# Two gated layers on one Trainium2 core: the routing input as one row, and the first rows' matmuls and side work in another order

## The chip, the cores and the metric

The kernel runs on one core of a Trainium2 chip. The metric is the device time of one execution in microseconds (us), lower is better; three executions are shown and their median counts. A profile of one further execution gives the busy time and the waits of each engine: TensorE (PE, with its weight loads as PEld), VectorE (DVE), ScalarE (ACT), GpSimd (POOL) and SyncE (SP).

## The reference

There are 8 rows of 256 positions and 128 features, in float32. Each row has 8 routing values in `cond_8`.

```python
x = x + L0(x, cond_8)     # expert = argmax(cond); down(silu(up(x) + bu) * (gate(x) + bg)) + bd
x = x + L1(x, cond_8)     # softmax(cond), top 2, weights normalised;
                          # sum of w_e * down_e(gelu(gate_e(x)) * up_e(x)), plus one shared MLP
```

In layer 0 the hidden width is 256, so an MLP has two chunks of 128. In layer 1 it is 512, so each of its three MLPs (shared, first expert, second expert) has four chunks. The experts' weights are picked by the routing values, so they can be fetched only once the index of the expert is known.

## The kernel before

**Layout.** Features lie on the partitions and the 256 positions of a row on the free axis, so every matmul is 128 x 128 weights against 128 x 256 moving values. Layer 0 of rows 0 and 1 is done with plain float32 matmuls, which the trace records as two instructions each. All other matmuls split weights and moving values in a rounded high part and the rest (`_hi`, `_lo`, type `fp32r`) and take three products: hi by hi, lo by hi, hi by lo (`product3`). ACT makes the high part of the weights by a cast (`round_*`), and POOL, in a few places DVE, makes the rest by a subtraction (`rest_*`).

**Order.** Each engine has its own program, written out by hand, and they meet at counting semaphores. An engine takes its instructions in that order. SP issues the loads: the routing values (`route_sb`), the same values spread over 128 partitions (`cond_sb`), the shared MLP's first piece, then, once DVE has found the experts (`routed`), row 0's layer 0 weights in two pieces (`w0_in_loaded` for biases, up and gate; `w0_loaded[0]` with the down weights too), row 1's in one (`w0_loaded[1]`), the shared MLP's second piece, and the first expert's first piece for row 0 (`w1_first_loaded`). ACT issues the load of rows 0 and 1 of x.

**The start on TensorE.** `keep_warm(12)` multiplies constants while the loads run. Then `up0_first(0)`, `gate0_first_rows(0)` (two chunks each), `down0_first(0)`, the same up and gate for row 1, and then layer 1 of row 0. Row 0's hidden chunk c needs `silu` on ACT of up chunk c and `product0` on DVE with gate chunk c; the down matmuls take the hidden chunks one by one (`h0_done`). `residual0(0)`, `round_x1(0)` and `rest_x1(0)` on DVE make the input of layer 1.

**Layer 1** has six steps a row (`layer1`), each a pair of chunks. TensorE works two steps ahead with gate and up (`up1`), then does the down product of the step (`down1`). In between lies layer 0 of the row two further on: `up0` after step 1, `down0` after step 5. Of POOL's results, `up1` needs the rest of its weights: `shared_split`, `w1_first_split`, `w1_split[k][0]`; `up0` needs `w0_lo_done`.

**The side work before the first step.** ACT: `round_shared(0)`, the Exp of the softmax, a table load by a dummy Silu, `silu(0)`, a table load by a dummy Gelu, `round_shared(1)`, `half_tanh(1)` (row 1 uses tanh for its sigmoid), `round_w1_first(0)`, `round_shared(2)`. DVE: routing, softmax weights, `product0(0)`, the residual, `rest_shared(1)`, `silu(1)`. POOL: `rest_shared(0)`, a wait for `shared_split[1]`, `sigmoid(1)`, `rest_w1_first(0)`, `rest_shared(2)`, `rest_w1_first(1)`, `rest_w0(2, 0)`, `rest_w1(2, 0)` and further rests without a pause. In step 0 of each later row POOL does `rest_w1` of the second expert's down weights and then `rest_w0` of the row two further on.

Of the kernel before, what the change touches and what calls it, by code (L numbers as in the profile page):

```python
# [66 lines left out]
WARM = 12  # L67
# [3 lines left out]
def program(nc, x_t, cond, w0_packed, w1_packed, shared_packed, out_t):  # L71
    ctx = ExitStack()
    with ctx:
# [10 lines left out]
        cond_sb = sb("cond_sb", [P, B, E])  # L84
# [56 lines left out]
        out0_ps = up0_ps  # L141

# [89 lines left out]
        cond_loaded = sem("cond_loaded")  # L232
        route_loaded = sem("route_loaded")
# [21 lines left out]
        def _(sp):  # L255
            sp.dma_start(route_sb[:, :], cond.rearrange("(b e) -> b e", e=E)).then_inc(route_loaded, 16)
            sp.dma_start(cond_sb[:, :, :].rearrange("p b e -> p (b e)"),
                         cond.partition_broadcast(P)).then_inc(cond_loaded, 16)
# [73 lines left out]
        def _(pool):  # L332
# [53 lines left out]
            def layer1(b, odd, first=False, with0=True, last=False, residual=True):  # L386

                pieces = b * len(W1_AT) + len(W1_AT) - 1
                for s in range(STEPS):
                    if first and s == 1:  # L390
                        rest_w1(*W1_AT[0][:2], pieces, 0)
                    elif s in W1_AT and not (first and s == 0):
                        k, n, ahead = W1_AT[s]
                        if not ahead or not last:
                            rest_w1(k, n, pieces + sorted(W1_AT).index(s), (odd + ahead) % 2)
                    if s in W0_AT and with0 and not (first and s == 0):
                        rest_w0(b + AHEAD, W0_AT[s])
                    if s == BIAS_AT and with0 and not first:
                        halve_bias(b + AHEAD)
                    if s == X_LO_AT and residual:  # L400
                        rest_x1(b + 1)
                    if s == SIGMOID_AT and with0 and not first:
                        sigmoid(b + AHEAD)
                    if s == X_AT and b + AHEAD + 1 < B:
                        rest_x(b + AHEAD + 1)
# [3 lines left out]
            pool.wait_ge(shared_split[1], 1)  # L409
# [14 lines left out]
        def _(act):  # L424
            act.dma_start(x[:, 0:AHEAD * S], x_piece(0)).then_inc(x_loaded[0], 16)
# [113 lines left out]
            round_shared(0)  # L539
            act.wait_ge(top_d_done, 1)  # L540
            nc.scalar.activation(top_e[:, :, :], top_d[:, :, :], ACT.Exp).then_inc(top_e_done, 1)
            act.wait_ge(zeroed, 1)
# [3 lines left out]
            round_shared(1)  # L546
            half_tanh(1)
            round_w1_first(0)
# [9 lines left out]
        def _(dve):  # L558
# [14 lines left out]
            dve.wait_ge(cond_loaded, 16)  # L573
            for b in range(B - 1):
                nc.vector.max(top_v[:, b, :], cond_sb[:, b, :])
            step(nc.vector.max(top_v[:, B - 1, :], cond_sb[:, B - 1, :]))
            nc.vector.tensor_tensor(top_d[:, :, :], top_v[:, :, :], top_v[:, :, 0:1].to_broadcast([P, B, E]),
                                    ALU.subtract).then_inc(top_d_done, 1)

            def rest_shared(n):  # L580
                lo, hi = SHARED_PIECES[n]
                dve.wait_ge(shared_hi_done[n], 1)
                nc.vector.tensor_tensor(w1_lo[0][:, lo:hi], w1_raw[0][0][:, lo:hi], w1_hi[0][:, lo:hi].bitcast(F32),
                                        ALU.subtract).then_inc(shared_split[n], 1)
# [101 lines left out]
            def layer1(b, odd, first=False, residual=True, with0=True, last=False):  # L686

                for s in range(STEPS):
                    if last and s == STEPS - 2:
                        rest_h(b * STEPS + s, s)  # L690
                        product(b * STEPS + s + 1, b, s + 1, HALF)
                    elif last and s == STEPS - 1:
                        rest_h(b * STEPS + s, s, HALF)
                    elif first and s in (0, SILU_AT):
                        rest_h(b * STEPS + s, s)
                        product(b * STEPS + s + 1, b, s + 1)
                    else:
                        if s < STEPS - 1:
                            product(b * STEPS + s + 1, b, s + 1)
                        else:  # L700
                            product((b + 1) * STEPS, b + 1, 0)
                        rest_h(b * STEPS + s, s)
                    if first and s == 0:
                        rest_x(AHEAD)
                    if s == 0 and not first:
                        residual1(b - 1)
                    if residual:
                        if s == (X_HI_AT if first else RESIDUAL_AT):
                            residual0(b + 1)
                    if first and s == TANH_AT:  # L710
                        sigmoid(AHEAD)
                        silu(AHEAD)
                    if with0:
                        if s == SILU_AT and not first:
                            silu(b + AHEAD)
                        if s == PRODUCT_AT:
                            product0(b + AHEAD)
                        if s == REST_AT:
                            rest_h0(b + AHEAD)
# [8 lines left out]
            rest_shared(1)  # L728
# [10 lines left out]
        def _(pe):  # L739
# [20 lines left out]
            def up0_first(b):  # L760

                pe.wait_ge(w0_loaded[b] if b else w0_in_loaded, 16)
                for c in range(C0):
                    cols = slice(UP0 + c * P, UP0 + (c + 1) * P)
                    last = nc.tensor.matmul(up0_at(b, c), raw0(b)[:, cols], row(x, b), start=True, stop=True)  # L765
                    if b == 0:
                        last.then_inc(up0_first_ready, 1)
                if b:
                    last.then_inc(up0_ready, 1)

            def gate0_first_rows(b):
                for c in range(C0):
                    cols = slice(GATE0 + c * P, GATE0 + (c + 1) * P)
                    last = nc.tensor.matmul(gate0_at(b, c), raw0(b)[:, cols], row(x, b), start=True, stop=True)  # L774
                    if b == 0:
                        last.then_inc(gate0_first, 1)
                if b:
                    last.then_inc(gate0_first, C0)

            def down0_first(b):  # L780

                pe.wait_ge(w0_loaded[b], 16)
                for c in range(C0):
                    pe.wait_ge(h0_done, b * C0 + c + 1)
                    cols = slice(DOWN0 + c * D, DOWN0 + (c + 1) * D)
                    last = nc.tensor.matmul(out0_at(b), raw0(b)[:, cols], chunk(h0_at(b), c),  # L786
                                            start=c == 0, stop=c == C0 - 1)
                last.then_inc(out0_ready, 1)
# [77 lines left out]
            def layer1(b, first=False, with0=True, last=False):  # L866

                for s in range(STEPS):
# [5 lines left out]
                    if first and s == 0:  # L874
                        down0_first(1)
# [12 lines left out]

            keep_warm(WARM)
            pe.wait_ge(x_loaded[0], 16)  # L890
            up0_first(0)
            gate0_first_rows(0)
            down0_first(0)
            up0_first(1)
            gate0_first_rows(1)
# [50 lines left out]
```

## Time and profile before

| what | value |
|---|---|
| three executions | 127.71, 128.10, 128.27 us; median 128.10 us |
| the profiled execution | 128.25 us, span in the profile 126.4 us |
| busy share of the span | PE 96%, PEld 92%, DVE 71%, ACT 80%, POOL 69% |
| matmul instructions | 1008, of them 12 on constants |
| moved by DMA | 18.85 MB, 149 GB/s over the span |
| chain that ended last | PE 91%, DMA 4%, DVE 1%, ACT 1% |

The profiled execution is 1.85 us longer than its span, which is what lies around the traced instructions. All sums are made inside the span. The records of matmuls have modelled ends, so the distance from start to start says more than a duration.

### The profile page before, as it was taken

What the parts mean: (1) busy time and instruction counts of PE and PEld (TensorE: products, weight loads), DVE (VectorE), ACT (ScalarE), POOL (GpSimd) and SP (SyncE); (2) the same over time, 40 slices, a digit from 0 to 9 for tenths busy, and PEclk for the clock granted to TensorE, in tenths of its full rate; (3) what the DMA queues carried; (4) which work ended last, traced back from release to release, by engine and by line L of the source; (5) the groups of instructions that cost most, each with busy time, mean ns of one, the idle gap of its engine ahead of it and who ended that gap; (6) DMA issues with size and microseconds to landing.
All of it is one profiled execution on the core that took longest, in us unless ns stands there. A gap on an engine that the chain in (4) does not pass through costs nothing.

```text
span 126.4 us, 2834 instructions
## 1 busy us (share of the span) xinstructions
PE 121.7 (96%) x1008; PEld 116.7 (92%) x1008; DVE 90.2 (71%) x176; ACT 100.5 (80%) x187; POOL 87.1 (69%) x76
## 2 busy tenths in 40 slices
PE   7969999999999999999999999999999999999991
PEld 2259999999999999999999999999999999999991
DVE  1375895997729974798739974698639975758591
ACT  4388999998679977998779977998769966985660
POOL 0121999999977995699587995699566971597000
PEclk9999999999999999999999999999999999999999
DMA  3789998495495029700783029300780010001001
GB/s 89 209 253 342 424 418 352 134 309 198 132 339 196 0 71 341 258 0 0 265 278 127 0 48 350 150 0 5 243 296 0 5 44 3 0 0 42 5 0 42
DMA packets 5934, 18.85 MB, mean 149 GB/s; under 512 B 800, under 2 KB 1952, under 8 KB 5920
## 3 DMA queue, kind: packets, MB, share of 16 engines
q1 hardware_dynamic: 5776, 18.41, 41.5%
q10 hardware_dynamic: 144, 0.26, 0.8%
q8 instruction: 8, 0.13, 0.5%
q14 instruction: 6, 0.05, 0.1%
HBM read 17.62 MB, written 1.05 MB: 148 GB/s over the span
## 4 chain that ended last, share of the span: by engine, by line
PE 91%; DMA 4%; DVE 1%; ACT 1%; SPq 1%; issue 1%; ACTq 0%
PE up_ps L742 11%; PE up_ps L746 11%; PE up_ps L743 11%; PE gate_ps L746 10%; PE gate_ps L742 10%; PE gate_ps L743 10%; PE out_ps L746 9%; PE out_ps L742 9%; PE out_ps L743 9%; DMA w_raw<-w 3%; PE up_ps L765 1%; DMA route_sb<-cond 1%; PE out_ps L786 1%; PE up_ps L786 1%; PE gate_ps L774 1%; ACT silu L460 1%
## 5 line engine op out<-in xcount | busy, mean ns | idle before, releaser
L351 POOL TENSOR_TENSOR w_lo<-w_raw,w_hi 128x512 fp32r<-128x512 f32 (+1 forms) x31 | 56.5, 1844 | 10.4 <-ACT w_hi L452 10.2
L663 DVE SCALAR_TENSOR_TENSOR up_ps<-gelu_h,mix,up_ps 128x512 f32<-128x512 f32 x31 | 23.4, 754 | 23.4 <-PE up_ps L746 22.4
L481 ACT ACTIVATE gelu_h<-gate_ps 128x512 f32<-128x512 f32 (+1 forms) x49 | 28.9, 592 | 10.3 <-PE gate_ps L746 10.1
L742 PE MATMUL up_ps<-x_hi,w_hi 128*128 128x256 f32 x107 | 29.6, 277 | 0.0
L743 PE MATMUL gate_ps<-x_hi,w_lo 128*128 128x256 f32 x107 | 29.5, 276 | 0.0
L746 PE MATMUL gate_ps<-x_lo,w_hi 128*128 128x256 f32 x107 | 29.5, 276 | 0.0
L742 PE MATMUL gate_ps<-x_hi,w_hi 128*128 128x256 f32 x107 | 29.5, 276 | 0.0
L743 PE MATMUL up_ps<-x_hi,w_lo 128*128 128x256 f32 x107 | 29.5, 276 | 0.0
L746 PE MATMUL up_ps<-x_lo,w_hi 128*128 128x256 f32 x107 | 29.5, 276 | 0.0
L679 DVE TENSOR_TENSOR h_lo<-up_ps,h_hi 128x512 fp32r<-128x512 f32 x42 | 28.7, 684 | 0.1
L452 ACT CAST w_hi<-w_raw 128x512 fp32r<-128x512 f32 (+1 forms) x31 | 26.0, 841 | 2.1 <-PE out_ps L746 2.1
L488 ACT CAST h_hi<-up_ps 128x512 fp32r<-128x512 f32 x42 | 24.5, 583 | 0.5 <-DVE up_ps L663 0.4
L746 PE MATMUL out_ps<-h_lo,w_hi 128*128 128x256 f32 x86 | 23.9, 278 | 0.0
L743 PE MATMUL out_ps<-h_hi,w_lo 128*128 128x256 f32 x86 | 23.7, 276 | 0.0
L742 PE MATMUL out_ps<-h_hi,w_hi 128*128 128x256 f32 x86 | 23.7, 276 | 0.0
L742 PEld LDWEIGHTS up_ps<-x_hi,w_hi 128*128 128x128 f32 x107 | 20.1, 188 | 0.1
L743 PEld LDWEIGHTS up_ps<-x_hi,w_lo 128*128 128x128 f32 x107 | 20.1, 188 | 0.0
L746 PEld LDWEIGHTS up_ps<-x_lo,w_hi 128*128 128x128 f32 x107 | 20.1, 188 | 0.0
L746 PEld LDWEIGHTS gate_ps<-x_lo,w_hi 128*128 128x128 f32 x107 | 20.1, 188 | 0.0
L742 PEld LDWEIGHTS gate_ps<-x_hi,w_hi 128*128 128x128 f32 x107 | 20.1, 188 | 0.0
L743 PEld LDWEIGHTS gate_ps<-x_hi,w_lo 128*128 128x128 f32 x107 | 20.1, 188 | 0.0
L746 PEld LDWEIGHTS out_ps<-h_lo,w_hi 128*128 128x128 f32 x86 | 16.1, 188 | 0.1
(100 smaller groups left out, 196.0 us busy)
## 6 DMA issues: line engine op xcount, KB each, us to landing
w_raw<-w SPq DMA_DIRECT2D x15, 768.0 KB, 4.8
w_raw<-w SPq DMA_DIRECT2D x7, 386.5 KB, 5.6
out_t<-x SPq DMA_DIRECT2D x8, 128.0 KB, 4.3
w_raw<-shared SPq DMA_DIRECT2D x3, 256.0 KB, 5.0
w_raw<-w SPq DMA_DIRECT2D x1, 512.0 KB, 6.4
x<-x_t SPq DMA_DIRECT2D x1, 512.0 KB, 7.9
w_raw<-w SPq DMA_DIRECT2D x1, 258.5 KB, 3.3
x<-x_t ACTq DMA_DIRECT2D x1, 256.0 KB, 2.8
```

Of the source, the lines that this page charges most:

```text
L351: nc.gpsimd.tensor_tensor(w1_lo[k][:, lo:hi], w1_raw[k][odd][:, lo:hi], w1_hi[k][:, lo:hi].bitcast(F32), ALU.subtract).then_inc(w1_split[k ...
L452: nc.scalar.copy(w1_hi[k][:, lo:hi], w1_raw[k][odd][:, lo:hi]).then_inc(w1_hi_done, 1)
L460: nc.scalar.activation(chunk(silu0[b], c), up0_at(b, c), ACT.Silu, bias=bias0(b, c)).then_inc(silu0_first, 1)
L481: nc.scalar.activation(gelu_h[s % H_RING][:, cols], gate1_ps[s % GATE_RING][:, cols], ACT.Gelu_apprx_tanh).then_inc(gelu_done, 1)
L488: nc.scalar.copy(h_hi[slot(n)][:, cols], h_at(s, parts)[:, cols]).then_inc(h_hi_done, 1)
L663: ins = nc.vector.scalar_tensor_tensor(h_at(s, parts)[:, cols], gelu_h[r][:, cols], mix[:, bass.ds(b * TOP_K + k - 1, 1)], up, ALU.mult, A ...
L679: nc.vector.tensor_tensor(h_lo[r][:, cols], h_at(s, parts)[:, cols], h_hi[r][:, cols].bitcast(F32), ALU.subtract).then_inc(h_lo_done, 1)
L742: nc.tensor.matmul(out, w_hi, m_hi, start=start, stop=False)
L743: nc.tensor.matmul(out, w_lo, m_hi, start=False, stop=False)
L746: return nc.tensor.matmul(out, w_hi, m_lo, start=False, stop=stop)
L765: last = nc.tensor.matmul(up0_at(b, c), raw0(b)[:, cols], row(x, b), start=True, stop=True)
L786: last = nc.tensor.matmul(out0_at(b), raw0(b)[:, cols], chunk(h0_at(b), c), start=c == 0, stop=c == C0 - 1)
```

## The change

The routing values are loaded as one row of 64 by ACT, and TensorE spreads them over the partitions by a matmul with ones into a bank of PSUM (`cond_ps`), between 4 and 7 matmuls on constants where there were 12. DVE's maxima read PSUM. ACT does the Exp before `round_shared(0)`, and `round_w1_first(0)` before `half_tanh(1)`. POOL does `rest_shared(1)` in place of DVE, and in each later row `rest_w0` comes before `rest_w1` of step 0. DVE does `rest_x(2)` one step later, after `residual0(1)`, and `silu(2)` in step 3 in place of 2. On TensorE row 0's matmuls go up 0, gate 0, up 1, gate 1; then down chunk 0, row 1's up chunk 0, down chunk 1, row 1's up chunk 1, row 1's gate.

```diff
-WARM = 12
+WARM_BEFORE, WARM = 4, 7
@@ SP and ACT, loads
-            sp.dma_start(cond_sb[:, :, :].rearrange("p b e -> p (b e)"),
-                         cond.partition_broadcast(P)).then_inc(cond_loaded, 16)
+            act.dma_start(cond_row[:, :], cond.rearrange("(o n) -> o n", o=1)).then_inc(cond_loaded, 16)
             act.dma_start(x[:, 0:AHEAD * S], x_piece(0)).then_inc(x_loaded[0], 16)
@@ POOL, layer1
                     if first and s == 1:
                         rest_w1(*W1_AT[0][:2], pieces, 0)
-                    elif s in W1_AT and not (first and s == 0):
+                    if s in W0_AT and with0 and not (first and s == 0):
+                        rest_w0(b + AHEAD, W0_AT[s])
+                    if s in W1_AT and not (first and s < 2):
                         k, n, ahead = W1_AT[s]
...
-                    if s in W0_AT and with0 and not (first and s == 0):
-                        rest_w0(b + AHEAD, W0_AT[s])
@@ POOL, start
             halve_bias(1)
-            pool.wait_ge(shared_split[1], 1)
+            rest_shared(1)
             sigmoid(1)
@@ ACT, start
-            round_shared(0)
             act.wait_ge(top_d_done, 1)
             nc.scalar.activation(top_e[:, :, :], top_d[:, :, :], ACT.Exp).then_inc(top_e_done, 1)
+            round_shared(0)
...
             round_shared(1)
+            round_w1_first(0)
             half_tanh(1)
-            round_w1_first(0)
@@ DVE, start and layer1
-            dve.wait_ge(cond_loaded, 16)
+            dve.wait_ge(cond_spread, 1)
             for b in range(B - 1):
-                nc.vector.max(top_v[:, b, :], cond_sb[:, b, :])
+                nc.vector.max(top_v[:, b, :], cond_ps[:, b * E:(b + 1) * E])
...
-                    if first and s == 0:
-                        rest_x(AHEAD)
...
+                    if first and s == X_HI_AT:
+                        rest_x(AHEAD)
                     if first and s == TANH_AT:
                         sigmoid(AHEAD)
-                        silu(AHEAD)
                     if with0:
-                        if s == SILU_AT and not first:
+                        if s == SILU_AT:
                             silu(b + AHEAD)
...
-            rest_shared(1)
             silu(1)
@@ PE, first rows
+            def in0_first_row():
+
+                pe.wait_ge(w0_in_loaded, 16)
                 for c in range(C0):
+                    for at, bank_at, ready in ((UP0, up0_at, up0_first_ready), (GATE0, gate0_at, gate0_first)):
+                        cols = slice(at + c * P, at + (c + 1) * P)
+                        nc.tensor.matmul(bank_at(0, c), raw0(0)[:, cols], row(x, 0), start=True, stop=True
+                                         ).then_inc(ready, 1)
+            def up0_second_row(c):
+
+                pe.wait_ge(w0_loaded[1], 16)
+                cols = slice(UP0 + c * P, UP0 + (c + 1) * P)
+                return nc.tensor.matmul(up0_at(1, c), raw0(1)[:, cols], row(x, 1), start=True, stop=True)
...
+            def spread_cond():
+
+                pe.wait_ge(cond_loaded, 16)
+                nc.tensor.matmul(cond_ps[:, 0:B * E], nc.const_aps.tensor(1.0, (1, P), F32), cond_row[:, :],
+                                 start=True, stop=True).then_inc(cond_spread, 1)
+
+            keep_warm(WARM_BEFORE)
+            spread_cond()
             keep_warm(WARM)
             pe.wait_ge(x_loaded[0], 16)
-            up0_first(0)
-            gate0_first_rows(0)
-            down0_first(0)
-            up0_first(1)
-            gate0_first_rows(1)
+            in0_first_row()
+            pe.wait_ge(w0_loaded[0], 16)
+            down0_first(0, 0)
+            up0_second_row(0)
+            down0_first(0, 1)
+            up0_second_row(1).then_inc(up0_ready, 1)
+            gate0_second_row()
```

## Rows read from the trace of the kernel before

**Rows 1.** The page: span, busy time and share of the engines.

```profile
span 126.4 us, 2834 instructions
PE 121.7 (96%) x1008; PEld 116.7 (92%) x1008; DVE 90.2 (71%) x176; ACT 100.5 (80%) x187; POOL 87.1 (69%) x76
```

**Rows 2.** Timeline of PE to 12 us: start, us, line, out<-in, count [idle before].

```profile
0.76 5.28 PE L887 MATMUL out_ps<-const-bfloat16-1.0 128*128 128x512 bf16 x12 [0.76 <-PEq L939]
6.96 0.67 PE L765 MATMUL up_ps<-x,w_raw 128*128 128x256 f32 x2 [0.92 <-DMA w_raw<-w]
7.47 0.59 PE L765 MATMUL gate_ps<-x,w_raw 128*128 128x256 f32 x2
...
9.25 1.10 PE L786 MATMUL out_ps<-h_first,w_raw 128*128 128x256 f32 x4 [0.32 <-DVE h_first L631]
10.19 1.03 PE L765 MATMUL up_ps<-x,w_raw 128*128 128x256 f32 x4
```

**Rows 3.** The chain that ended last: start us, us, what.

```profile
3.49 3.34 DMA w_raw<-w
...
34.12 0.32 PE up_ps L742
```

**Rows 4.** Timeline of ACT and DVE, 7.7 to 12.2 us.

```profile
7.74 0.47 ACT L460 ACTIVATE silu<-up_ps,w_raw 128x256 f32<-128x256 f32 x1 [0.32 <-PE up_ps L765]
...
8.62 0.48 DVE L631 SCALAR_TENSOR_TENSOR h_first<-gate_ps,w_raw,silu 128x256 f32<-128x256 f32 x1 [0.43 <-ACT silu L460]
...
10.54 0.62 ACT L536 CAST w_hi<-w_raw 128x512 fp32r<-128x512 f32 x1 [0.45 <-DMA w_raw<-shared]
...
11.31 0.84 ACT L468 ACTIVATE tanh<-up_ps,half_bup 128x256 f32<-128x256 f32 x2
```

**Rows 5.** DMA issues to 7 us: out<-in, queue, count, KB, us from issue to landing.

```profile
w_raw<-w SPq DMA_DIRECT2D x1, 386.5 KB, 4.5
w_raw<-w SPq DMA_DIRECT2D x1, 258.5 KB, 3.3
x<-x_t ACTq DMA_DIRECT2D x1, 256.0 KB, 2.8
w_raw<-w SPq DMA_DIRECT2D x1, 256.0 KB, 5.1
...
cond_sb<-cond SPq DMA_DIRECT2D x1, 32.0 KB, 3.3
```

**Rows 6.** Timeline of SP's queue: two of these issues.

```profile
5.16 0.34 SPq L277 DMA_DIRECT2D w_raw<-w  x1
...
6.15 0.33 SPq L297 DMA_DIRECT2D w_raw<-w  x1
```

**Rows 7.** Stretches: us, busy of PE, PEld, DVE, ACT, POOL; PEclk, DMA share, GB/s.

```profile
3.00:4.00 1.00, 1.00 (x4) 0.29 (x2) 0.00 (x0) 0.00 (x0) 0.00 (x0) 1.00 0.47 147
...
7.00:8.00 1.00, 1.00 (x5) 0.90 (x6) 0.84 (x5) 0.67 (x3) 0.09 (x1) 1.00 0.94 280
```

**Rows 8.** Timeline of POOL, 12 to 34 us.

```profile
12.35 0.63 POOL L378 TENSOR_SCALAR sigmoid<-tanh 128x512 f32<-128x512 f32 x1 [2.45 <-DVE w_lo L583]
12.93 1.31 POOL L357 TENSOR_TENSOR w_lo<-w_raw,w_hi 128x512 fp32r<-128x512 f32 x1
...
18.30 5.12 POOL L351 TENSOR_TENSOR w_lo<-w_raw,w_hi 128x1024 fp32r<-128x1024 f32 x3
...
32.70 1.29 POOL L339 TENSOR_TENSOR w_lo<-w_raw,w_hi 128x512 fp32r<-128x512 f32 x1
```

**Rows 9.** POOL's line 351 to 25 us: count, ns of the shortest, median, longest.

```profile
L351 POOL TENSOR_TENSOR w_lo<-w_raw,w_hi x3: 1301/1491/2422, 18.3 to 21.9; 128x512 fp32r<-128x512 f32 x2, 128x1024 fp32r<-128x1024 f32 x1
```

**Rows 10.** POOL alone over a stretch: us, busy, PEclk, DMA share, GB/s.

```profile
12.35:35.70 23.35, 23.26 (x20) 1.00 0.76 286
```

**Rows 11.** Timeline of PE where gate weights of the second expert come first.

```profile
20.99 0.28 PE L742 MATMUL gate_ps<-x_hi,w_hi 128*128 128x256 f32 x1
21.11 0.28 PE L743 MATMUL gate_ps<-x_hi,w_lo 128*128 128x256 f32 x1
```

More of the change, by code:

```diff
@@ L81, in sem @@
             return ctx.enter_context(nc.semaphore(name))
-        cond_sb = sb("cond_sb", [P, B, E])
+        cond_row = sb("cond_row", [1, B * E])
         top_v = sb("top_v", [P, B, E])
@@ L141, in program @@
         out0_ps = up0_ps
+        cond_ps = gate1_ps[1]
         def loaded(b, odd):
@@ L232, in program @@
         cond_loaded = sem("cond_loaded")
+        cond_spread = sem("cond_spread")
         route_loaded = sem("route_loaded")
@@ L570, in step @@
                 dve.wait_ge(route_step, steps[0])
-            dve.wait_ge(cond_loaded, 16)
+            dve.wait_ge(cond_spread, 1)
             for b in range(B - 1):
-                nc.vector.max(top_v[:, b, :], cond_sb[:, b, :])
-            step(nc.vector.max(top_v[:, B - 1, :], cond_sb[:, B - 1, :]))
+                nc.vector.max(top_v[:, b, :], cond_ps[:, b * E:(b + 1) * E])
+            step(nc.vector.max(top_v[:, B - 1, :], cond_ps[:, (B - 1) * E:B * E]))
             nc.vector.tensor_tensor(top_d[:, :, :], top_v[:, :, :], top_v[:, :, 0:1].to_broadcast([P, B, E]),
                                     ALU.subtract).then_inc(top_d_done, 1)
[L580 to L584, printed above, removed]
             def softmax_sum():
@@ L758, in product3_pair @@
                     product3(chunk(bank, 1), w_hi[:, cols], w_lo[:, cols], m_hi, m_lo, True, True).then_inc(ready, 1)
-            def up0_first(b):
-                pe.wait_ge(w0_loaded[b] if b else w0_in_loaded, 16)
+            def in0_first_row():
+                pe.wait_ge(w0_in_loaded, 16)
                 for c in range(C0):
[L764 to L769, printed above, removed]
@@ L771, in gate0_first_rows @@
-            def gate0_first_rows(b):
+                    for at, bank_at, ready in ((UP0, up0_at, up0_first_ready), (GATE0, gate0_at, gate0_first)):
[6 more added lines that the diff above has]
+                return nc.tensor.matmul(up0_at(1, c), raw0(1)[:, cols], row(x, 1), start=True, stop=True)
@@ L772, in gate0_first_rows, with gate0_second_row @@
+            def gate0_second_row():
                 for c in range(C0):
                     cols = slice(GATE0 + c * P, GATE0 + (c + 1) * P)
[L774 to L788, printed above, removed]
+                    last = nc.tensor.matmul(gate0_at(1, c), raw0(1)[:, cols], row(x, 1), start=True, stop=True)
+                last.then_inc(gate0_first, C0)
@@ L790, in up0, with down0_first @@
+            def down0_first(b, c):
+                pe.wait_ge(h0_done, b * C0 + c + 1)
+                cols = slice(DOWN0 + c * D, DOWN0 + (c + 1) * D)
+                ins = nc.tensor.matmul(out0_at(b), raw0(b)[:, cols], chunk(h0_at(b), c), start=c == 0, stop=c == C0 - 1)
+                if c == C0 - 1:
+                    ins.then_inc(out0_ready, 1)
             def up0(b):
@@ L874, in layer1 @@
                     if first and s == 0:
-                        down0_first(1)
+                        down0_first(1, 0)
+                        down0_first(1, 1)
                     down1(b * STEPS + s, b, s, first, HALF if last and s == STEPS - 1 else 1)
```

## The prediction

> **What bounds the kernel now.** I read the page first: PE is busy for 121.7 of the 126.4 us of the span [rows 1]. An order can then give back only the start, the end, and holes between matmuls. So next I read the chain that ended last. It begins with the loads, reaches PE at 6.96 us and stays there almost to the end, in pieces of 0.11 us, which is the distance from one split matmul to the next [rows 11]. One piece stands out: 0.32 us at 34.12 us, about 0.20 us too long [rows 3]. The reader is to see two things there: PE has one hole in its steady part, and all else that the change can win is before 12 us.
>
> The timeline of PE shows the start. Twelve matmuls on constants run from 0.76 to 6.04 us. PE idles 0.92 us until row 0's weights are in, begins at 6.96, goes on at 0.43 to 0.5 us a chunk, idles 0.32 us before the down product at 9.25, and begins row 1 at 10.19 [rows 2]. Row 1's up and gate are four chunks; with the 0.43 us of a float32 chunk they end at 10.19 + 4 x 0.43 = 11.91 us. There layer 1 begins. Call that point U. From U on it is all work, so before any other wait the change is worth what it moves U.
>
> Then POOL, since the change gives it more to do. It is busy 23.26 of 23.35 us between 12.35 and 35.70 [rows 10]: for this stretch POOL has no slack, and whatever makes its first instruction there late makes all of them late. Who waits for it? The hole at 34.12 is `up0(3)`; it needs `rest_w0(3, 0)`, which POOL ends at 32.70 + 1.29 = 33.99 us [rows 3, 8]. Likewise `up1` of the second expert starts on PE at 20.99 us and needs `rest_w1(2, 0)`, which ends at 18.30 + 2.42 = 20.72 [rows 8, 9, 11]. From POOL's end to PE's start the hole shows 34.12 - 33.99 = 0.13 in the chain's times, and 0.17 if the matmul is put where its successors say. I take 0.17, so here PE has 20.99 - 20.72 - 0.17 = 0.10 us of slack over POOL. PE can't run more than 0.10 us ahead of its old times at this place unless POOL does too. This is the main reason why I expect little.
>
> **The change part by part.**
>
> Routing as one row. Removed: a load of 32 KB in pieces of 256 B with 3.3 us to landing [rows 5] and its issue on SP. SP's later loads of experts wait for `routed`, so they are not issued earlier; only the shared MLP's first piece is, by some 0.4 us. Added: a small load ahead of x on ACT's queue (x then lands some 0.4 us later, hidden, for PE wants it only at 6.96), a matmul, and DVE's maxima from PSUM. The spread matmul has 64 columns; nothing shown is so small, so I bound it by nothing below and by a float32 chunk of 256 columns, 0.43 us, above, and take 0.2. The warm-up is then 11 x 0.43 + 0.2 = 4.9 us in place of 12 x 0.43 = 5.2: PE idles some 0.2 us more before 6.96, under the wait for weights. DVE's softmax starts about 1.5 us earlier; DVE had idled 0.43 us before `h_first` [rows 4], so this isn't on the path, but covers the earlier `product0` below. If its PSUM reads were twice as slow they would still be covered.
>
> Does the removed load bring the weights in sooner? Between 3 and 4 us the 16 DMA engines are busy 0.47 and move 147 GB/s, while from 7 to 8 us they are busy 0.94 and move 280 [rows 7]. The early stretch is poor use of the engines, and the broadcast is what is pending in it. Bounds: from nothing (the queue waits for latency, not work) to 0.54 us, the difference between the 3.34 us of row 0's weights and the 2.8 us in which the equally large load of x lands [rows 3, 5]. I take 0.3 us for all later landings, nearer the lower half, since the small load leaves but its issue partners stay.
>
> By the Trainium skill (DMA: Bandwidth & Descriptors, "Specifications") pieces below 512 B do not move at line rate; the low GB/s of that stretch agrees. The same page ("Issuing engines are not separate DMA queues") says that putting the small load on ACT's queue in place of SP's saves only the issue; by that rule alone the weights would come no earlier than the removed 128 pieces allow, which is the lower bound again.
>
> Row 0 by chunks. Gate chunk 0 ends one chunk (0.43 us) earlier. Hidden chunk 0 then starts on DVE when silu chunk 0 is done: 7.74 + 0.47 + 0.04 = 8.25 in place of 8.62 [rows 4]. PE's down chunk 0 can start 8.25 + 0.48 + 0.15 = 8.88 us, 0.37 earlier than 9.25. Silu chunk 1 comes 0.43 us later, hidden chunk 1 ends near 9.61, and the down chunk 1 could start at 9.75; row 1's up chunk 0 covers that, 9.31 to 9.75, if row 1's weights are there. So U could be 8.88 + 0.07 + 6 x 0.43 = 11.53, 0.38 earlier.
>
> They aren't there. Row 1's weights are issued at 5.16 and take 4.5 us: 9.66 [rows 5, 6]. Before, nobody asked for them until 10.19. Now `up0_second_row(0)` asks at 9.31, starts at 9.66 + 0.13 = 9.79, and down chunk 1, the residual and all that follows stand behind it. From its start to U are 0.07 + 5 x 0.43 = 2.22 us and thus U = 12.01, 0.10 later than before. With landings 0.3 us earlier U = 11.71, 0.20 earlier. The ends for U are thus a loss of 0.10 and a gain of 0.38.
>
> Side work before layer 1. On ACT `half_tanh(1)` now stands behind `round_w1_first(0)`, whose load is issued at 6.15 and takes 5.1 us: 11.25 [rows 5, 6]. A cast takes 0.62 us and the next instruction of ACT starts some 0.1 before it ends, so tanh ends at 11.25 + 0.02 + 0.52 + 0.84 = 12.63 in place of 12.15 [rows 4]. On POOL `rest_shared(1)` starts after ACT's cast (11.16, [rows 4]) and takes about 1.3, as each such piece on POOL does [rows 8]: 12.50, where DVE's had released `sigmoid(1)` just before 12.35. `sigmoid(1)` needs both: 12.66 in place of 12.35 [rows 8]. So with unchanged landings POOL's full stretch begins 0.31 us late; with landings 0.3 us earlier it is 12.36, no change, and with 0.5 us some 0.2 early. What DVE saves, nobody waits for: its chain to the first hidden pair goes through `sigmoid(1)`.
>
> What is late next: `rest_w1_first(0)` ends 14.24 + the same shift, PE wants it at U + 2.74 = 14.65 in the old count, so 0.24 of slack, wider than the 0.10 at 20.99. There the net is: PE's gain is min(gain of U, 0.10 - POOL's shift). For landings 0.3 earlier: min(0.20, 0.09) = 0.09 gained. For unchanged ones: 0.21 lost.
>
> POOL's `rest_w0` ahead of `rest_w1`. `rest_w0(3, 0)` ends one instruction earlier, 1.29 us before 33.99, and the hole of 0.20 us at 34.12 goes. `rest_w1(2, 1)` ends 1.29 later, near 34.0; `down1` of the second expert in that row wants it at about 39 us. ACT has cast the w0 part by then, so POOL doesn't wait there. In later rows POOL has pauses of over a microsecond in which both orders fit. SP's reload of that buffer waits for the later `rest_w1`, 1.3 us later, for weights used a row on. All at nothing.
>
> `rest_x(2)` and `silu(2)` later: `x_first_lo` is wanted by `up0(2)` at 19.6 us, counted in matmul spacings from U, and would come near 18.9; `silu(2)` moves one step behind work that PE wants sooner. Nothing, in either direction; if `rest_x(2)` were late, by at most its own 0.5 us.
>
> **The sum:** 0.09 + 0.20 = 0.29 us gained: 126.4 - 0.3 = 126.1 of span, 127.95 us for such an execution. The profiled one lies 0.15 above the median, so 127.8 us for the median of some runs. What a measurement of this kernel tells from no change is 0.5%, 0.64 us; my forecast is thus "no change that can be told".
>
> **The rivals.**
>
> Nothing gained, 128.1 us. The landings stay; PE loses 0.21 by 21 us and gets back 0.20 at 34. For it: the small load may not be what held the queue. Against it: the poor use from 3 to 4 us. 16%.
>
> All landings half a microsecond earlier or more. Then PE starts at 6.46, POOL's stretch 0.2 to 0.34 us earlier, and the gain is 0.3 to 0.44 there plus 0.20: 127.6 to 127.45, and lower if row 1's weights come earlier still. For it: x takes 2.8 us for the same bytes. Against: row 0's weights still share with the shared MLP. 20%.
>
> Slower: the clock. The twelve warm-up matmuls have 512 columns at 0.43 us apart, which is the lower level of 1.2 GHz, although PEclk reads 1.00 there [rows 2, 7]; from 6.96 on float32 records are 0.215 us apart, the 2.4 GHz level. What had been going before the rise was unbroken work. Now there is a wait for `cond_loaded` after the fourth and a shorter warm-up. If the rise comes after the first work, each float32 chunk of row 0 costs 0.43 more; from two chunks on (0.86 - 0.29 = 0.57) it is slower, and with six it is 128.1 + 2.6 - 0.3 = 130.4. I take four, 129.5. For it: 0.2 to 0.3 us less work, a later gap. Against: the row of 64 values should land at 2.1 as `route_sb` does, before the four end at 2.47. 8%.
>
> The Trainium skill (TensorE: Matmul & The Clock Gate, Part 1) says that the slow clock is the default and that sustained activity releases it, and that the point varies from run to run. The spacings agree.
>
> **The numbers.** Forecast 56%, with its own range of 127.5 to 128.2. To 20% the case of half a microsecond, half of which passes 0.5%; with 10 in 100 for what I have not seen in the forecast's favour that makes faster 0.20. Slower 0.08, same 0.72. The range of 127.2 to 128.5 takes in all but the clock and a part of the fastest.
>
> **What the profile after would show.** The spread matmul near 2.5 us and top_v maxima near 3. Row 0's first matmul at 6.5 to 6.96. Down chunk 0 about 1.9 us after it, then a wait of PE for DMA before row 1's up chunk 0: the step that I am surest of. `sigmoid(1)` on POOL between 12.1 and 12.7. A short hole on PE before 20.99's matmul if U gained over 0.1. No long piece near 34 us. I am wrong if POOL's stretch begins before 12.0, if row 0's records are 0.43 apart, or if loads of a later row come late because of SP.

## The result: 1.85% slower, and the profile after

The changed kernel takes 130.34 us (median of four: 129.91, 130.28, 130.40, 130.83) against 127.99 us of the kernel before beside it; the ratio is 1.0185 with a 95% interval of 1.0141 to 1.0228. The forecast was 127.8 us with a range of 127.2 to 128.5. A gain of 0.3 us was forecast and a loss of 2.35 came. The ratios here and below leave out executions more than 1.5% above the fastest of the same kernel, while the medians take in all.

The page after, to be laid beside [rows 1]. PE is as full as before, in a longer span.

```profile
span 128.5 us, 2835 instructions
PE 123.1 (96%) x1009; PEld 117.9 (92%) x1009; DVE 92.9 (72%) x175; ACT 100.8 (78%) x187; POOL 88.5 (69%) x77
```

PE's timeline, start, duration, then idle before and releaser. It answers to [rows 2, 3].

```profile
6.44 0.67 PE L759 MATMUL up_ps<-x,w_raw 128*128 128x256 f32 x2 [0.25 <-DMA w_raw<-w]
...
8.47 0.67 PE L778 MATMUL out_ps<-h_first,w_raw 128*128 128x256 f32 x2
8.97 0.59 PE L766 MATMUL up_ps<-x,w_raw 128*128 128x256 f32 x2
...
10.94 0.47 PE L745 MATMUL gate_ps<-x_hi,w_hi 128*128 128x256 f32 x1
...
11.49 0.28 PE L746 MATMUL up_ps<-x_hi,w_lo 128*128 128x256 f32 x1
12.32 0.38 PE L749 MATMUL gate_ps<-x_lo,w_hi 128*128 128x256 f32 x1 [0.56 <-DVE x_lo L647]
...
19.57 0.28 PE L739 MATMUL out_ps<-h_lo,w_hi 128*128 128x256 f32 x1
21.02 0.35 PE L735 MATMUL up_ps<-x_hi,w_hi 128*128 128x256 f32 x1 [1.18 <-issue]
...
28.13 0.35 PE L735 MATMUL out_ps<-h_hi,w_hi 128*128 128x256 f32 x1
28.32 0.28 PE L736 MATMUL out_ps<-h_hi,w_lo 128*128 128x256 f32 x1
```

The start went better than forecast: row 0's weights landed at 6.30 us, down chunk 0 at 8.47, layer 1 with its record at 10.94 in place of 11.72, 0.78 us ahead. Then come two holes that the kernel before hasn't: 0.83 us from one start to the next at 12.32, and 1.45 us at 21.02, where about 0.11 is normal. At both places PE needs a rest of x (`x_lo`). For the first the profile names it as what ended the wait; the second it puts down to "issue", and there it is read from the times, 20.93 for the end of `x_lo` and 21.02 for PE's start. Here are the two DVE instructions that make them, and what POOL does meanwhile.

```profile
10.56 0.29 DVE L643 CAST x_hi<-x 128x256 fp32r<-128x256 f32 x1
...
10.88 1.38 DVE L647 TENSOR_TENSOR x_lo<-x,x_hi 128x256 fp32r<-128x256 f32 x1
...
18.37 2.56 DVE L667 TENSOR_TENSOR x_lo<-x,x_hi 128x256 fp32r<-128x256 f32 x1
```

```profile
10.59 1.40 POOL L345 TENSOR_TENSOR w_lo<-w_raw,w_hi 128x512 fp32r<-128x512 f32 x1 [1.48 <-ACT w_hi L537]
...
18.26 5.05 POOL L351 TENSOR_TENSOR w_lo<-w_raw,w_hi 128x1024 fp32r<-128x1024 f32 x3 [0.28 <-ACT w_hi L453]
```

In the kernel before the same two took 0.43 and 0.54 us:

```profile
11.23 0.43 DVE L652 TENSOR_TENSOR x_lo<-x,x_hi 128x256 fp32r<-128x256 f32 x1
...
16.48 0.54 DVE L672 TENSOR_TENSOR x_lo<-x,x_hi 128x256 fp32r<-128x256 f32 x1
```

Now each ends 0.27 to 0.29 us after POOL's running instruction: 12.26 behind 11.99, and 20.93 behind 20.64, the end of the first of the three (2.38 us). This looks like an instruction that is held until POOL's ends, and not like one that is slowed; the runs below test it.

The third part of the loss is in no wait. The stretches of PE after (first fence) and before (second) show it in the count of matmuls in 4 us; the granted clock is 1.00 in both.

```profile
29.00:33.00 4.00, 4.00 (x36) 1.00 0.31 122
...
37.00:41.00 4.00, 4.00 (x36) 1.00 0.78 285
41.00:45.00 4.00, 4.00 (x36) 1.00 0.00 1
```

```profile
29.00:33.00 4.00, 4.00 (x38) 1.00 0.27 103
...
37.00:41.00 4.00, 4.00 (x38) 1.00 0.63 225
41.00:45.00 4.00, 4.00 (x38) 1.00 0.00 1
```

Averaged over many starts the spacing after is 0.1177 us from the hole at 21 until 46 us, but for a stretch near 27 to 28 us, and 0.1133 from then on; before, it is 0.1133 nearly throughout.

From start to start, the last matmul comes at 125.59 in place of 123.42, 2.17 us later. That is -0.78 (start) + 0.83 (first hole) + 1.42 (second hole with the matmul behind it) + 0.08 (28.13) - 0.20 (the hole at 34 us is gone) and what is left, 0.82, for the wide spacing. Counted from its own side that is some 195 matmuls at 0.0044 us more, 0.86 us.

### The profile page after: what moved, and what is told of

It reads as the page before. It is cut to its first block, busy times and chain, and to the rows that moved or that the text cites. A ratio compares the mean times of both kernels' runs of the same rounds, so it can differ in the third digit from the quotient of the medians.

```text
span 128.5 us, 2835 instructions
## 1 busy us (share of the span) xinstructions
PE 123.1 (96%) x1009; PEld 117.9 (92%) x1009; DVE 92.9 (72%) x175; ACT 100.8 (78%) x187; POOL 88.5 (69%) x77
## 4 chain that ended last, share of the span: by engine, by line
PE 90%; DMA 3%; DVE 2%; issue 1%; SPq 1%
PE up_ps L735 11%; PE up_ps L739 11%; PE up_ps L736 11%; PE gate_ps L739 10%; PE gate_ps L736 10%; PE gate_ps L735 9%; PE out_ps L739 9%; PE out_ps L735 9%; PE out_ps L736 9%; DMA w_raw<-w 2%; DVE x_lo L647 1%; DMA route_sb<-cond 1%; PE out_ps L778 1%; PE up_ps L759 1%; PE up_ps L778 1%
## 5 line engine op out<-in xcount | busy, mean ns | idle before, releaser
L351 POOL TENSOR_TENSOR w_lo<-w_raw,w_hi 128x512 fp32r<-128x512 f32 (+1 forms) x31 | 56.4, 1846 | 10.9 <-ACT w_hi L453 10.8
L339 POOL TENSOR_TENSOR w_lo<-w_raw,w_hi 128x512 fp32r<-128x512 f32 (+1 forms) x12 | 12.3, 1026 | 8.2 <-ACT w_hi L444 8.2
```

The lines of the kernel that those rows point to most:

```text
L339: nc.gpsimd.tensor_tensor(w0_lo[:, cols], raw0(b)[:, lo:hi], w0_hi[:, cols].bitcast(F32), ALU.subtract).then_inc(w0_lo_done, 1)
L351: nc.gpsimd.tensor_tensor(w1_lo[k][:, lo:hi], w1_raw[k][odd][:, lo:hi], w1_hi[k][:, lo:hi].bitcast(F32), ALU.subtract).then_inc(w1_split[k ...
```

## The experiments

Times below are medians, and ratios are to the kernel before beside them. "After" is the changed kernel.

**One step back: `rest_x(2)`**

```diff
--- after
+                    if first and s == 0:
+                        rest_x(AHEAD)
-                    if first and s == X_HI_AT:
-                        rest_x(AHEAD)
```

> The changed kernel with rest_x(2) on DVE back in step 0. Theory A (DVE's subtraction of two SBUF operands is held until POOL's running instruction ends): started near 16.5 us it meets the end of a POOL instruction and takes 0.4 to 0.8 us, so PE's hole of 1.45 us at 21.02 us is gone; the hole at 12.32 us stays. The matmul spacing of 0.1177 us between 21 and 47 us goes too if it hangs on that hole. Time 127.9 us, ratio to the kernel before 0.995 to 1.005; with the wide spacing left, 128.7. Rival B (the hole comes from the place behind residual0 or from silu(2) one step later, not from POOL): silu(2) is still late, some hole of 0.5 us or more stays before 21 us, 129.3 us or more.

Measured: 129.37 us, ten executions in two clusters, five from 128.46 to 128.73 and five from 130.01 to 130.79. The ratio of 1.0033 (0.9986 to 1.008) leaves out the three longest, which are as much this kernel's as the others; the medians of all are 0.97% apart. The profile is of an execution of 130.01 us, from the upper cluster. The hole of 1.45 us is gone, but on DVE first the cast and then both subtractions are held.

```profile
10.59 1.34 DVE L643 CAST x_hi<-x 128x256 fp32r<-128x256 f32 x1
11.97 0.71 DVE L647 TENSOR_TENSOR x_lo<-x,x_hi 128x256 fp32r<-128x256 f32 x1
...
16.96 1.23 DVE L667 TENSOR_TENSOR x_lo<-x,x_hi 128x256 fp32r<-128x256 f32 x1
```

```profile
10.52 1.27 POOL L345 TENSOR_TENSOR w_lo<-w_raw,w_hi 128x512 fp32r<-128x512 f32 x1 [1.37 <-ACT w_hi L537]
...
16.63 1.28 POOL L339 TENSOR_TENSOR w_lo<-w_raw,w_hi 128x512 fp32r<-128x512 f32 x1
```

POOL began 0.07 us ahead of the cast here, and 0.03 us behind it in the profile of after. The first to start goes through; in after the cast cost POOL 0.14 us (1.40 against 1.26). `rest_x(2)` began at 16.96, half a microsecond later than in the kernel before, so it met the next POOL instruction and waited for that one's end. The expected 127.9 was a miss, even for the lower cluster: the place in the program doesn't fix who is first. That this order is what makes the two clusters fits the one profile, but isn't shown, as none is from the lower cluster.

**One step back: `rest_shared(1)` on DVE**

```diff
--- after
@@ POOL
-            rest_shared(1)
+            pool.wait_ge(shared_split[1], 1)
@@ DVE
             rest_x1(0)
+            rest_shared(1)
             silu(1)
```

> The changed kernel with rest_shared(1) back on DVE and POOL waiting for it. Theory A: rest_x1(0) takes 0.43 us in place of 1.38 and PE's hole of 0.83 us at 12.32 us is gone, but DVE's rest_x(2) is still released only when POOL's 1024 wide subtraction ends near 20.7 us, so PE begins up0(2) at 21.0 us as before and nothing is gained: 130.2 us, ratio to the changed kernel within 0.3%. Rival B (the two holes are independent losses that add): 0.7 us faster than the changed kernel, 129.6 us.

Measured: 129.31 us, ratio 1.0111 (1.006 to 1.0162). `rest_x1(0)` is back at 0.43 us and the first hole gone. The second is there, 1.60 us, and ends at 20.62 with POOL's instruction. I had expected it to end at the same time as in after; POOL, though, began its 1024 wide piece 0.42 us earlier (17.84 against 18.26). So theory A missed, and the one microsecond gained is more than rival B's 0.7. In the profiles it is 1.11 us at the last matmul: 0.41 from the earlier end of the second hole, and 0.70 from there on, where this profile has no wide spacing.

**Both back**

> The changed kernel with both DVE steps where they were: rest_x(2) in step 0 and rest_shared(1) on DVE. Theory A: both holes are gone and what remains are the gains: earlier landings, and no hole at 34 us. 127.5 us, ratio to the kernel before 0.993 to 0.999, held back by POOL's stretch from 12.2 us. Rival B: a loss stays of 1 us or more, from the table loads, the PSUM reads or the queue order, 129 us.

Measured: 128.18 us, ratio 1.0016 (0.9983 to 1.0049). These two steps account for 1.7 of the 1.85%. The gain that theory A expected (0.993 to 0.999) isn't there: the profile has losses of 0.1 to 0.3 us at 14, 20.8 and 26.4 us.

**The kernel before with `rest_x(2)` late, nothing else**

```diff
--- before
-                    if first and s == 0:
-                        rest_x(AHEAD)
+                    if first and s == X_HI_AT:
+                        rest_x(AHEAD)
```

> The kernel before with one part alone: rest_x(2) one step later, behind residual0(1). Theory A: DVE's rest_x(2) starts at 18.6 us under POOL's 1024 wide subtraction of 18.30 to 20.72 us and ends 0.26 us after it, near 20.95; PE waits from 19.7 to 21.1 us. 129.4 us, or 130.0 if the wide matmul spacing of the changed kernel comes with the hole. Ratio 1.011 to 1.017. Rival B (the place alone is harmless): it takes 0.5 us, ends at 19.1 and nothing changes, ratio 0.998 to 1.002.

Measured: 129.09 us, ratio 1.0077 (1.0043 to 1.0111), slower by less than theory A's 1.1% and clearly not rival B's nothing. The profile has the hole in full, 1.47 us, with the same instruction held:

```profile
17.90 2.56 DVE L672 TENSOR_TENSOR x_lo<-x,x_hi 128x256 fp32r<-128x256 f32 x1
```

It costs about 1.0 us and not 1.4, and part of the difference is seen: with PE this late POOL is in time at 34 us, so the hole of 0.20 us there is gone. The wide spacing didn't follow. This is `rest_x(2)` by itself: its place alone makes the kernel before slower.

**POOL's piece in halves**

```diff
--- after
-            rest_w1(2, 0, 1, 0)
+            pool.wait_ge(w1_hi_done, 1)
+            for lo in (0, DOWN1 // 2):
+                cols = slice(lo, lo + DOWN1 // 2)
+                ins = nc.gpsimd.tensor_tensor(w1_lo[2][:, cols], w1_raw[2][0][:, cols], ...)
+            ins.then_inc(w1_split[2][0], 1)
```

> The changed kernel with POOL's first rest_w1(2, 0), 1024 wide, in two instructions of 512. Theory A (DVE is held until the running POOL instruction ends, not by POOL's work as such): rest_x(2) starts near 18.37 us as before, POOL's first half ends near 19.5 us, rest_x(2) ends 0.27 us later, 19.8, in place of 20.93; PE's hole at 21.02 us shrinks from 1.34 to 0.2 to 0.4 us and the time falls by 0.9 to 1.1 us, 129.3 us. Rival B (something else ends the wait): hole and time as in the changed kernel, 130.3 us.

Measured: 129.63 us, ratio 1.0128 (1.0074 to 1.0181). POOL does the same work, and DVE is let go half way:

```profile
18.43 1.46 DVE L672 TENSOR_TENSOR x_lo<-x,x_hi 128x256 fp32r<-128x256 f32 x1
```

```profile
18.32 2.72 POOL L419 TENSOR_TENSOR w_lo<-w_raw,w_hi 128x512 fp32r<-128x512 f32 x2 [0.36 <-ACT w_hi L458]
```

The first half ends at 19.61 and DVE's instruction at 19.89, within 0.1 us of what was worked out, and the hole on PE is 0.28 in place of 1.45 us. Between the two profiles the last matmul comes 1.04 us earlier, as expected; between the medians of four the time fell by 0.7, less than the 0.9. Why the medians fell by less isn't shown; a wide spacing from 12.5 to 17 us, which the profile of after doesn't have, cost this one 0.14 us.

**One SBUF operand against two.** In both, `rest_x(2)` stands where after has it and also releases `x1_done`. In the first it reads PSUM for one operand.

```diff
--- after
-                nc.vector.tensor_tensor(row(x_lo, b), row(x, b), row(x_hi, b).bitcast(F32),
-                                        ALU.subtract).then_inc(x_first_lo, 1)
+                nc.vector.tensor_tensor(row(x_lo, b), out0_at(1), row(x_hi, b).bitcast(F32),
+                                        ALU.subtract).then_inc(x1_done, 1)
```

> The changed kernel, with rest_x(2) at its new place, reading row 1's down product in PSUM in place of x in SBUF (so that x_lo of row 2 holds wrong values) and releasing x1_done itself. One operand in SBUF in place of two, all else alike. Theory A: it takes 0.4 to 0.5 us under the same POOL instruction, x_lo is there near 18.9 us and PE has no hole before up0(2). Rival B (any work of DVE at that place is slowed): 2.5 us as in the changed kernel.

> The match to the run with one SBUF operand: the same semaphores, but rest_x(2) reads x and x_hi, both in SBUF. Theory A: 2.3 to 2.6 us, ends 0.26 us after POOL's 1024 wide instruction, PE has a hole of 1.3 us or more before up0(2); ACT, which waits for x1_done behind it, is late too, so the hole can be 2 us. Rival B: as the run with one operand.

Measured, one execution each: 128.91 us with one, 130.93 us with two. In the second the cast of `x_hi` was held as well (1.39 us), so the two times say less than the two instructions. Each runs under a POOL instruction of 1024 columns, the first of those below it, that began 0.11 or 0.12 us before:

```profile
18.43 0.41 DVE L669 TENSOR_TENSOR x_lo<-up_ps,x_hi 128x256 fp32r<-128x256 f32 x1
```

```profile
18.32 5.12 POOL L351 TENSOR_TENSOR w_lo<-w_raw,w_hi 128x1024 fp32r<-128x1024 f32 x3 [0.33 <-ACT w_hi L453]
```

```profile
18.99 2.54 DVE L669 TENSOR_TENSOR x_lo<-x,x_hi 128x256 fp32r<-128x256 f32 x1
```

```profile
18.87 3.80 POOL L351 TENSOR_TENSOR w_lo<-w_raw,w_hi 128x1024 fp32r<-128x1024 f32 x2 [0.78 <-ACT w_hi L453]
```

PE has no hole before `up0(2)` in the first, 1.50 us in the second. With the halves this settles it for `rest_x(2)`: what is held is a subtraction of DVE that reads two operands in SBUF, and it is held until POOL's running subtraction ends. The Trainium skill states it as a rule (SBUF — State Buffer, "Who interferes with whom"): DVE's second read path is shared with GpSimd and is a lock for the whole instruction, taken by whoever starts first; an instruction of DVE with at most one SBUF input, outside its two-port modes, doesn't meet it. The runs agree on the two operands, on the one, and on the whole length of the hold. The cast of `x_hi` has one input and was still held or holding; by the rule it would be in a two-port mode, which no trace here names.

**One more read from the other place**

```diff
--- after
-APART = (0, 3, 11, 23, 35)
+APART = (0, 3, 7, 11, 23, 35)
```

> The changed kernel with one more step, number 7 (row 1, step 1, near 34 us), whose hidden chunks lie in the buffer set apart next to the weights. In the changed kernel the matmuls are 0.1177 us apart from the hole at 21 us until step 11, the next that uses this buffer, near 46 us, and 0.1133 after it. Theory C (a hole can leave PE in a slower pace, and reading the moving values from the other place ends it): the wide spacing ends near 36 us, and the time falls by 10 us / 0.1177 x 0.0044 = 0.37 us, 129.9 us. Rival D (the wide spacing is tied to time or to the DMA traffic of that stretch): it goes on to 46 us, 130.3 us.

Measured: 130.13 us, ratio 1.0174 (1.0139 to 1.0208). By times alone this is no difference from after. The one profile speaks for theory C: the spacing, wide again from 28 us, goes from 0.118 to 0.113 near 35 us and stays there, while in after it stays wide past 41 us under about the same DMA traffic. (From 21 to 27 us it isn't wide here, though the hole at 21 is there with 1.38 us.)

```profile
29.00:33.00 4.00, 4.00 (x37) 1.00 0.36 133
33.00:37.00 4.00, 4.00 (x37) 1.00 0.89 245
37.00:41.00 4.00, 4.00 (x38) 1.00 0.76 284
```

A wide spacing is also seen from 12.4 to 17 us, between the first hole and step 0, which reads the same buffer. So it mostly follows a hole of PE, and it ends at the next step whose moving values lie in the buffer set apart. What starts it, and what in PE changes pace, isn't shown.

**The row of routing values alone**

```diff
--- before
-            sp.dma_start(cond_sb[:, :, :]..., cond.partition_broadcast(P)).then_inc(cond_loaded, 16)
+            act.dma_start(cond_row[:, :], ...).then_inc(cond_loaded, 16)
@@ PE
-            keep_warm(WARM)
+            keep_warm(WARM_BEFORE)
+            spread_cond()
+            keep_warm(WARM)
```

> The kernel before with the routing values as one row, the spread matmul, and 4 and 7 warm-up matmuls; nothing else. What is asked is what the removed broadcast is worth. By the trace row 0's weights landed 2.78 us after their issue in the changed kernel and 3.34 in the one before, and row 1's near 8.9 in place of 9.66. Theory A (the gain at the start is stopped by POOL's full stretch): the first matmul on weights at 6.4 to 6.5 us, layer 1 starts 0.4 us earlier, but no more than 0.1 to 0.4 us of it is left at the end: 127.7 to 127.9 us, ratio 0.997 to 0.999. Rival (the early landings are the chip's, not the change's): no difference, ratio 0.999 to 1.001.

Measured: 128.06 us, ratio 0.9996 (0.9958 to 1.0035). No gain can be told. PE's first matmul on weights is at 6.60 us, but the run of before with `rest_x(2)` late, with its broadcast in place, had it at 6.54. From issue to landing row 0's weights took 2.93 us here, and with the broadcast 3.34, 2.92 and 2.74 us in three profiles, so the 6.96 of [rows 2] isn't the broadcast's price.

**All three DVE steps back**

> The changed kernel with rest_shared(1) on DVE, rest_x(2) in step 0 and silu(2) in step 2 as before; what is left is the row of routing values, the chunk order, ACT's two moves and POOL's order. Theory C (the run with two of them back still had a hole of 0.37 us at 26.4 us, because silu(2) stands ahead of product and rest_h in step 3): this hole goes, and with it the executions in which a wide spacing follows it: 127.6 us, ratio to the kernel before 0.994 to 0.998, and a narrower spread. Rival: silu(2) is hidden, 128.2 us as with two back.

Measured: 128.38 us, ratio 1.0029 (0.9999 to 1.0058): a miss. The hole at 26 us is gone, as forecast, yet nothing is gained. The profile, of an execution of 128.65 us, shows a loss of its own, the wait that the prediction called the surest:

```profile
9.96 0.70 PE L774 MATMUL up_ps<-x,w_raw 128*128 128x256 f32 x2 [0.62 <-DMA w_raw<-w]
```

**`silu(2)` alone back in step 2**

```diff
--- after
                     if first and s == TANH_AT:
                         sigmoid(AHEAD)
+                        silu(AHEAD)
-                        if s == SILU_AT:
+                        if s == SILU_AT and not first:
```

> The changed kernel with silu(2) alone back in step 2. Both long DVE instructions stay. Theory C: the hole at 28.1 us is gone, so the spacing of 0.118 us that the hole at 21 us leaves ends with step 3, which reads the buffer set apart near 26.7 us, and doesn't come back: 0.16 + 0.0045 x 155 = 0.9 us less than the changed kernel, 129.4 us. Rival (silu(2) off the path): 130.3 us and wide spacing until 46 us.

Measured: 130.47 us, ratio 1.0196 (1.0158 to 1.0233): the time doesn't fall. In the profile the hole at 28 us is gone and the spacing is 0.1135 from 28 us on, as expected, but the cast of `x_hi` is held (1.24 us), and layer 1's second matmul starts at 12.14 in place of 11.25. From the end of the hole at 21 us to the last matmul this profile is 0.69 us shorter than that of after; the late start takes it back. With four executions the worth of this step in the median stays open.

**POOL's order alone**

```diff
--- before
-                    elif s in W1_AT and not (first and s == 0):
+                    if s in W0_AT and with0 and not (first and s == 0):
+                        rest_w0(b + AHEAD, W0_AT[s])
+                    if s in W1_AT and not (first and s < 2):
```

> The kernel before with POOL's rest_w0 ahead of rest_w1 in the later rows, nothing else. Theory A: the hole of 0.2 us at 34.1 us goes, nothing else changes, 127.8 us, ratio 0.997 to 0.999. Rival (the later rest_w1 delays a reload or down1): 128.1 us or more.

Measured: 127.87 us, ratio 0.9975 (0.9952 to 0.9999), the size forecast. Its profile caught an execution of 129.3 us in which TensorE's clock fell back: the last warm-up matmuls were 0.22 us apart, the level of 2.4 GHz; then came 1.87 us without a matmul, and from 8 to 10 us 0.50 was granted and row 0's chunks were 0.86 us apart, the level of 1.2 GHz.

```profile
6.92 0.83 PE L765 MATMUL up_ps<-x,w_raw 128*128 128x256 f32 x2 [1.87 <-DMA w_raw<-w]
7.54 1.06 PE L765 MATMUL gate_ps<-x,w_raw 128*128 128x256 f32 x2
8.40 1.06 PE L774 MATMUL gate_ps<-x,w_raw 128*128 128x256 f32 x2
```

That is near the prediction's slow rival and its 129.5 us, but in a kernel with the long warm-up, and by a clock that fell again and not by one that rose late. It isn't what made after slow, whose row 0 chunks are 0.43 us apart and whose granted clock is 1.00 throughout.

**Two parts together, and a third.** The routing row with POOL's order on the kernel before; then also row 0's up and gate by chunks, with its down product whole.

> The kernel before with two parts of the change: the row of routing values with its warm-up, and POOL's rest_w0 ahead of rest_w1. No DVE step moved, no change of PE's order, ACT's order as before. Theory A: POOL's full stretch starts at 12.0 in place of 12.35 us and the hole at 34 us is gone, both kept to the end: 127.6 us, ratio 0.995 to 0.998. Rival: the early landing of this run is worth nothing, as in the run with the row alone, and it equals POOL's order alone: 127.9 us.

> As the run with these two parts, and row 0's up and gate by chunks, but its down product whole before row 1's up. Theory A (POOL's full stretch sets the pace until 26 us, so an earlier start of PE is lost to it): layer 1 starts 0.2 to 0.4 us earlier, a short wait for POOL near 14 or 21 us takes it back, and the time is that of the other run within 0.1 us. Rival: PE's earlier start is kept, another 0.3 us faster, 127.3 us.

Measured: 127.72 us, ratio 0.9959 (0.994 to 0.9979), and 127.66 us, ratio 0.9966 (0.9935 to 0.9996). The first is faster than the kernel before and than the changed one; whether it beats POOL's order alone can't be told. The second is no further gain that can be told, and its profile says why: from the first matmul on weights to layer 1 it takes 4.76 us (6.31 to 11.07), as in the first (6.47 to 11.23) and in the kernel before. What up and gate by chunks win is lost again in the down product done whole, so theory A's earlier start of layer 1 wasn't there to be tested, nor was its wait at 14 or 21 us. The slowest execution of the first (128.86 us) was the one profiled, and its `rest_x(2)` is held too, in its old place: it starts at 16.53 and takes 1.41 us, under a POOL instruction that began at 16.37.

## Why the prediction was wrong, step by step

The two steps that failed are the third and the fourth below: two moves of work on DVE and POOL that the sum put at nothing. The signs of being wrong that the prediction named for POOL's stretch and the clock didn't come (12.16 us; chunks 0.43 us apart).

- **That PE's work leaves only the start and holes to win:** right for where gains can come from; what the change could lose it left out. Layer 1 began 0.78 us earlier, beyond the bound of 0.38: 0.52 of it because all weights landed half a microsecond or more before [rows 5], 0.26 by the order of the matmuls (4.50 in place of 4.76 us from the first one to layer 1). The 0.52 can't be put down to the removed broadcast, as the run with the row alone shows.
- **Row 1's weights stop the mixed order of PE:** seen in size once, 0.62 us in the run with all DVE steps back; in the profile of after the weights were in by 8.9 us and PE went on. Right as a mechanism, wrong as the likely case.
- **`rest_shared(1)` on POOL, "DVE saves, nobody waits for it":** the step that failed first. I looked at when POOL's stretch would begin, and not at what DVE does while POOL works. `round_x1(0)` and `rest_x1(0)` stand just there. `rest_x1(0)` took 1.38 us in place of 0.43, and PE lost 0.83 us at 12.32; with the step back this hole is gone. That `sigmoid(1)` and POOL's stretch begin no later was right (12.16).
- **`rest_x(2)` later: "nothing, in either direction; if late, by at most its own 0.5 us":** the step that failed most. Moved from the end of a 512 wide POOL instruction under the start of a 1024 wide one it took 2.56 us, and the hole with what follows is 1.42 us. Three runs pin it: the same move in the kernel before (1.0 us slower), halves of POOL's piece, and one SBUF operand. The wide spacing behind the holes, 0.82 us, is a loss that no term of the sum had.
- **`silu(2)` later at nothing:** every profile of a changed kernel with it in step 3, eight with after, has a start to start of 0.17 to 0.71 us at 26 to 29 us, and the two with it back in step 2 have none. Its price in the median wasn't separated; the pair of profiles of after and of `silu(2)` alone back differs by 0.69 us behind the hole at 21 us, nearly all of it the wide spacing that comes back at 28 us in after.
- **POOL's order takes away the hole at 34 us, 0.20 us:** right in that the hole is gone. The medians differ by 0.16 us (127.87 against 128.03), and the interval of the ratio reaches from nothing to 0.6 us.
- **POOL sets how far PE may run ahead:** seen, and small. With both steps back PE starts a gate product at 14.15 us, 0.06 after POOL ends its rest, and loses 0.18 us there and 0.1 near 20.8. Where POOL's stretch began as much earlier as PE, nothing was lost: in the run with the row alone layer 1 and POOL's stretch are both 0.37 us ahead, and so is the last matmul. No run changes this wait alone.
- **The rivals:** none was it. The landings half a microsecond earlier came, as one rival had them, but what they brought was lost in the holes. The trace of before had the evidence on DVE and POOL. While POOL's first subtraction ran from 5.83 to 7.09 us, a DVE product of two SBUF operands of 16 columns took 0.69 us, and its like half a microsecond after POOL's end took 0.17:

```profile
6.43 0.69 DVE L593 TENSOR_TENSOR rw<-top_e,row_b 128x16 f32<-128x16 f32 x1
...
7.60 0.17 DVE L600 TENSOR_TENSOR rw_n<-rw,row_b 128x16 f32<-128x16 f32 x1
```

The first ended at 7.12, just behind POOL. The prediction doesn't speak of it.

## What to carry to other kernels

When work moves between DVE and POOL, or DVE's steps move in time, list every DVE instruction with two operands in SBUF, and every cast from SBUF to SBUF, that will run under a POOL instruction that reads SBUF, as POOL's subtractions here do, and price each at what is left of the longest one it can meet, not at its own length. Put such an instruction where POOL waits, give it a PSUM operand, or cut POOL's instructions short; and where the two starts are within a tenth of a microsecond, either may be first, so that one run can have two clusters of times. A group whose longest is several times its shape's usual length is the sign to look for in the first trace.

## What the runs showed of the hardware beyond that

- Order of start decides between DVE and POOL: a cast that began 0.03 us ahead took 0.29 us and stretched POOL's instruction from 1.26 to 1.40; begun 0.07 us behind, it took 1.34 us.
- After some holes, and once without one, PE's split matmuls are 0.1177 us apart in place of 0.1133, with the granted clock at 1.00, for up to 25 us; it ended in each profile at a step whose moving values lie in the buffer set apart (near 17, 26.7, 35 or 46 us). A hole of 1.60 us at 20.62 wasn't followed by it, one of 0.28 us at 19.99 was, and in the profile with the row and POOL's order it is there from 11.65 to 16 us with no hole ahead of it; what decides is open.
- Of 29 executions of the kernel before, in the round of the row alone, most lie between 127.6 and 128.4 us and four between 128.8 and 129.6. Its own profile didn't catch such a one; in its near relatives a clock that fell back made one and a held `rest_x(2)` another, so these are likely causes and not shown ones.
